# A recommender's two dense layers on one core: the second layer's products one tile later, loads of w1 ahead of waiting loads of w2, and small tables ahead of low parts

## The chip, the cores and the metric

The kernel runs on one core of a Trainium2 chip. The metric is the time of one execution on the device in microseconds (us). Before the change the median of three runs is 1096.52 us (1096.45 to 1097.48). The engines are named as the profile names them: PE multiplies matrices and writes to the banks of PSUM, ACT applies functions, DVE does elementwise work and statistics, POOL gathers rows, and SP's queue issues the DMAs (transfers). Each engine works through its own list of instructions in order and waits on semaphores: counters that other engines raise.

## What is computed

The reference takes 1024 samples. Embeddings of ids are gathered, a session of 30 steps goes through two bidirectional GRU layers, and 15 features of 128 numbers each are put side by side (1920 in all). Then come two dense layers, each behind a normalisation over the batch:

```python
x = _bn(concat, bn_g, bn_b)
h = jax.nn.relu(x @ w1.T + b1)            # 1852 outputs
h = jnp.concatenate([cont_features, h, sum_sq, sq_sum, second, sq_cont, neighbor_prices], axis=1)
h = _bn(h, bn_g, bn_b)
h = jax.nn.relu(h @ w2.T + b2)            # 256 outputs
return jax.nn.sigmoid(h @ wout + bout)
```

## The kernel before, in words

Features lie on the partitions and the 1024 samples along the free axis, in two halves of 512 columns. The GRUs fill the first 780 us or so; the change touches nothing of them. What it touches is the stage of the two dense layers, the last 300 us.

**The first dense layer** makes its 1852 outputs in 15 tiles of 128, numbered m = 0 to 14. I call the work of PE on one of them D1(m): `dense1` (line 656). For each half it runs 11 features times three products (`feature_products`, line 641: each weight and each input is held as a high and a low part, and high x high, high x low and low x high are added up) and three products for the four small-table features (`onehot_products`, line 648). The results of tile m go to PSUM banks 2·(m % 2) and 2·(m % 2) + 1, one for each half. Between the two halves PE runs `table_product` (line 631, called TP here) of the tile after, m + 1: four small products that make the raw table of that tile, in a bank of the other parity. Before it, PE waits until ACT has emptied both banks of that parity (`s_m1e`).

**The second dense layer** adds up 16 input tiles in banks 4 to 7. Its input n = 1 is the tile of other rows (`other`); input n = m + 2 is tile m of the first layer, normalised. I call PE's twelve products for one input D2(n): `dense2` (line 669). They read `y_hi`, `y_lo`, `w2_hi` and `w2_lo`, of each of which there is only one buffer.

**ACT** in each turn of its loop (lines 858 to 863) runs, in this order: `relu1(m)` (two activations, one for each half, from PSUM to `h1`, line 852, then a square root for the deviation, line 836), `split_hi(m + 2)` (the high part of w1's tile, line 764), and `second_high(m + 2)` (line 844), which writes `y_hi` and first waits for `s_m2` of n - 1, that is for the end of D2(m + 1), whose input it overwrites.

**DVE** in each turn (lines 1133 to 1139) runs `normalise(m)` (statistics of both halves of `h1`, some operations on one column, and the scaling of `h1` in place, line 1075), then `second_low(m + 2)` (line 1095: it waits for w2's tile and for D2(m + 1), copies `w2_hi`, waits for `y_hi`, then makes `y_lo`, line 1103, and `w2_lo`, line 1105), `split_lo(m + 2)` (line 1024) and `tables(m + 2)` (line 1077: five steps on the table from TP).

**SP** in each turn (lines 403 to 412) waits until w1's buffer of tile m is used up, loads w1's tile m + 2 into it (line 410), waits for `second_low(m + 2)` and loads w2's tile m + 2 (line 412). Both weights have two buffers, by parity.

PE's order is written out by hand (lines 693 to 707). Short: D1(0); D1(1) with TP(2) and then D2(1) between its halves; then D2(2), D1(2), D2(3), D1(3), and so on to D2(13), D1(13); then D2(14), D1(14), D2(15), D2(16). At the end come the last two activations and the product with `wout` (line 711) and the sigmoid (line 872).

Of the kernel before, what the change touches and what calls it, by code (L numbers as in the profile page):

```python
# [23 lines left out]
MT = 15  # L24
# [58 lines left out]
def rec_kernel(nc, d, out):  # L83
# [5 lines left out]
    with ctx:  # L89
        def sb(name, shape, dt=F32):  # L90
            return ctx.enter_context(nc.sbuf_tensor(name, shape, dt))

        def sem(name):
            return ctx.enter_context(nc.semaphore(name))
# [41 lines left out]
        w2r = sb("w2r", [P, 3, N2])  # L136
        w1r = sb("w1r", [P, 2, FT, P])
# [23 lines left out]
        h1 = sb("h1", [P, 2, B])  # L161
# [91 lines left out]
        s_w1 = [sem(f"w1_loaded{i}") for i in range(2)]  # L253
        s_hi, s_lo = sem("w1_high_part"), sem("w1_low_part")
# [5 lines left out]
        s_tp = sem("table_product")  # L260
        s_tab = sem("table_parts")
        s_yhi, s_ylo = sem("second_input_high_part"), sem("second_input_and_weights_low_parts")
# [4 lines left out]
        s_w2 = [sem(f"w2_loaded{i}") for i in range(3)]  # L267
# [19 lines left out]
        def _(sp):  # L287
# [84 lines left out]
            for q, (l, c, S) in enumerate(ORDER):  # L372
# [23 lines left out]
                if q == AT[1, 0, HALF + 5]:  # L396
# [3 lines left out]
                    sp.dma_start(other[R_NEIGH:R_NEIGH + N_NEIGH, :], d["neigh_T"]).then_inc(s_oth, 16)  # L400
                    sp.dma_start(wout[:], d["wout"]).then_inc(s_oth, 16)
                    sp.dma_start(bout[:], d["bout"]).then_inc(s_oth, 16)
            with sp.Fori(0, MT // 2) as i:
                for u in range(2):
                    m = i * 2 + u

                    sp.wait_ge(s_lo, m + 1)
                    sp.sem_inc(s_tick_sp, 1)
                    sp.wait_ge(s_tp, m + 1)
                    sp.dma_start(w1r[:, u], d["w1"][m + 2]).then_inc(s_w1[u], 16)  # L410
                    sp.wait_ge(s_ylo, m + 3)
                    sp.dma_start(w2r[:, u], d["w2"][:, m + 2]).then_inc(s_w2[u], 16)
            sp.wait_ge(s_w2[1], 16 * (MT // 2 + 1))
            sp.wait_ge(s_ye, 1)
            sp.dma_start(out, y).then_inc(s_out, 16)
# [68 lines left out]
        def _(pe):  # L484
# [4 lines left out]
                             start=True, stop=True).then_inc(s_tabps, 1)  # L489
# [141 lines left out]
            def table_product(par, w_w1, w_m1e, bank=None):  # L631

                bank = 2 * par if bank is None else bank
                pe.wait_ge(s_w1[par], w_w1)
                pe.wait_ge(s_m1e, w_m1e)
                for t in range(NS):
                    last = nc.tensor.matmul(ps[32 * t:32 * t + 32, bank, 0:P], emb_n[:, t, :], w1r[:, par, t, :],
                                            start=True, stop=True, tile_position=(0, 32 * t))
                last.then_inc(s_tp, 1)
# [16 lines left out]
            def dense1(m, par, w_w1, w_m1e, between=None):  # L656

                pe.wait_ge(s_lo, m + 1)
                pe.wait_ge(s_tab, 5 * m + 5)
                for half in range(2):  # L660
                    for k in range(FD):
                        feature_products(par, half, k)
                    onehot_products(par, half)
                    if half == 0:
                        table_product(1 - par, w_w1, w_m1e)
                        if between is not None:
                            between()

            def dense2(n, start=False, stop=False):

                pe.wait_ge(s_ylo, n + 1)
                for w, x in ((w2_lo, y_hi), (w2_hi, y_lo), (w2_hi, y_hi)):
                    for m2 in range(2):
                        for half in range(2):
                            last = nc.tensor.matmul(ps[:, 4 + 2 * m2 + half, :], w[:, m2 * P:(m2 + 1) * P],  # L675
                                                    x[:, half * CW:(half + 1) * CW], start=(start and w is w2_lo),
                                                    stop=(stop and w is w2_hi and x is y_hi), skip_group_check=True)
                last.then_inc(s_m2, 1)
# [15 lines left out]
                onehot_products(0, half)  # L694

            pe.wait_ge(s_sum, 4)
            dense1(1, 1, 32, 4, between=lambda: dense2(1, start=True))
            with pe.Fori(0, MT // 2 - 1) as i:
                for u in range(2):
                    m = i * 2 + u  # L700
                    dense2(m + 2)
                    dense1(m + 2, u, (i + (u + 3) // 2 + 1) * 16, m * 2 + 6)
            dense2(MT - 1)

            dense1(MT - 1, 0, (MT // 2 + 1) * 16, 2 * MT)
            dense2(MT)
            dense2(MT + 1, stop=True)
            pe.wait_ge(s_m2e, 4)
            for half in range(2):
                for m in range(2):  # L710
                    last = nc.tensor.matmul(ps[0:1, half, :], wout[:, m:m + 1], h2[:, m, half * CW:(half + 1) * CW],
                                            start=(m == 0), stop=(m == 1))
# [164 lines left out]
        def _(dve):  # L877
# [176 lines left out]
            def normalise(par, m, src, col, at):  # L1054

                for half in range(2):
                    if m is not None:
                        dve.wait_ge(s_m1e, m * 2 + half + 3)
                    last = V.bn_stats(st2[:, par, half, :], src[:, half * CW:(half + 1) * CW])  # L1059
                last.then_inc(s_bn, 1)  # L1060
                dve.wait_ge(s_bn, at + 1)
                dve.sem_inc(s_tick_dve, 1)
                V.bn_aggr(mv2[:, par, :], st2[:, par].rearrange("p a b -> p (a b)")).then_inc(s_bn, 1)
                dve.wait_ge(s_bn, at + 2)
                V.tensor_scalar(fold2[:, par, 0:1], mv2[:, par, 1:2], EPS, None, ALU.add).then_inc(s_bn, 1)
                dve.wait_ge(s_dev, 1 if m is None else m + 2)
                V.reciprocal(fold2[:, par, 1:2], fold2[:, par, 0:1]).then_inc(s_bn, 1)
                dve.wait_ge(s_bn, at + 4)
                V.tensor_tensor(fold2[:, par, 2:3], fold2[:, par, 1:2], bn2[:, 0, col], ALU.mult).then_inc(s_bn, 1)
                dve.wait_ge(s_bn, at + 5)  # L1070
                V.tensor_tensor(fold2[:, par, 3:4], fold2[:, par, 2:3], mv2[:, par, 0:1], ALU.mult).then_inc(s_bn, 1)
                dve.wait_ge(s_bn, at + 6)
                V.tensor_tensor(fold2[:, par, 4:5], bn2[:, 1, col], fold2[:, par, 3:4], ALU.subtract).then_inc(s_bn, 1)
                dve.wait_ge(s_bn, at + 7)
                V.tensor_scalar(src, src, fold2[:, par, 2:3], fold2[:, par, 4:5], ALU.mult, ALU.add).then_inc(s_norm, 1)

            def tables(m, par, w_m1, bank=None):

                def step(k, ins):
                    ins.then_inc(s_tab, 1)  # L1080
                    dve.wait_ge(s_tab, m * 5 + k)
                    dve.sem_inc(s_tick_dve, 1)

                dve.wait_ge(s_tp, m + 1)
                dve.sem_inc(s_tick_dve, 1)
                if w_m1 is not None:
                    dve.wait_ge(s_m1, w_m1)
                src = ps[:, 2 * par if bank is None else bank, 0:P]
                step(1, V.tensor_copy(tab[:, par, 0, :], src))
                step(2, V.tensor_tensor(tab_rest[:, 0, :], src, tab[:, par, 0, :], ALU.subtract))  # L1090
                step(3, V.tensor_copy(tab[:, par, 1, :], tab_rest[:, 0, :]))
                step(4, V.tensor_tensor(tab_rest[:, 1, :], tab_rest[:, 0, :], tab[:, par, 1, :], ALU.subtract))
                V.tensor_copy(tab[:, par, 2, :], tab_rest[:, 1, :]).then_inc(s_tab, 1)

            def second_low(n, slot, w_w2, src):

                dve.wait_ge(s_w2[slot], w_w2)
                dve.sem_inc(s_tick_dve, 1)
                if not isinstance(n, int) or n > 1:
                    dve.wait_ge(s_m2, n - 1)  # L1100
                V.tensor_copy(w2_hi[:], w2r[:, slot, :]).then_inc(s_w2hi, 1)
                dve.wait_ge(s_yhi, n)
                V.tensor_tensor(y_lo[:], src, y_hi[:], ALU.subtract)
                dve.wait_ge(s_w2hi, n)
                V.tensor_tensor(w2_lo[:], w2r[:, slot, :], w2_hi[:], ALU.subtract).then_inc(s_ylo, 1)
# [27 lines left out]
            with dve.Fori(0, MT // 2) as i:  # L1133
                for u in range(2):
                    m = i * 2 + u
                    normalise(u, m, h1[:, u, :], bass.ds(m, 1), m * 7 + 7)
                    second_low(m + 2, u, (i + 1) * 16, h1[:, u, :])
                    split_lo(m + 2, u, m * 2 + 2)
                    tables(m + 2, u, m * 2 + 2)
            normalise(0, MT - 1, h1[:, 0, :], slice(MT - 1, MT), 7 * MT)  # L1140
            second_low(MT + 1, 0, 16 * (MT // 2 + 1), h1[:, 0, :])

# [106 lines left out]
```

## Time and profile before

| what | value |
|---|---|
| median of 3 runs | 1096.52 us (1096.45 to 1097.48) |
| the profiled execution | 1093.9 us, span 1092.1 us |
| PE busy in the span | 979.3 us (90%) |
| DVE, ACT, POOL busy | 651.5, 485.8, 385.1 us |
| mean granted clock of PE | 0.962 |

The span runs from the first to the last instruction of the profiled execution; that execution was 1.8 us longer than its span and 2.6 us shorter than the median of the three runs. All positions below are us from the start of the span. A granted clock of 1.00 is 2.4 GHz, one of 0.50 is 1.2 GHz.

### The profile page before, as it was taken

What the parts mean: (1) busy time and instruction counts of PE and PEld (TensorE: products, weight loads), DVE (VectorE), ACT (ScalarE), POOL (GpSimd) and SP (SyncE); (2) the same over time, 40 slices, a digit from 0 to 9 for tenths busy, and PEclk for the clock granted to TensorE, in tenths of its full rate; (3) what the DMA queues carried; (4) which work ended last, traced back from release to release, by engine and by line L of the source; (5) the groups of instructions that cost most, each with busy time, mean ns of one, the idle gap of its engine ahead of it and who ended that gap; (6) DMA issues with size and microseconds to landing.
All of it is one profiled execution on the core that took longest, in us unless ns stands there. A gap on an engine that the chain in (4) does not pass through costs nothing.

```text
span 1092.1 us, 14044 instructions
## 1 busy us (share of the span) xinstructions
PE 979.3 (90%) x4995; PEld 435.4 (40%) x5010; DVE 651.5 (60%) x1126; ACT 485.8 (44%) x695; POOL 385.1 (35%) x373
## 2 busy tenths in 40 slices
PE   1578777899999999999998999787899999999996
PEld 0122222233333222332222222122477777777774
DVE  5143343466666678788789989688764344343441
ACT  0143343465555555666565665688521121121212
POOL 6777777777777376566104000000000000000000
PEclk9988888899999999999998999899999999999998
DMA  7998899999998599889553332233112112111110
GB/s 102 97 79 104 70 70 70 99 93 109 121 80 144 106 101 168 107 125 122 144 152 99 101 106 69 77 96 90 44 42 75 49 41 82 41 53 69 41 46 1
DMA packets 46020, 95.11 MB, mean 87 GB/s; under 512 B 14542, under 2 KB 18058, under 8 KB 45964
## 3 DMA queue, kind: packets, MB, share of 16 engines
q0 software_dynamic: 11520, 23.62, 34.3%
q1 hardware_dynamic: 34444, 70.77, 20.4%
q8 instruction: 33, 0.54, 0.2%
q14 instruction: 23, 0.19, 0.1%
HBM read 77.83 MB, written 15.86 MB: 86 GB/s over the span
## 4 chain that ended last, share of the span: by engine, by line
PE 82%; DVE 8%; ACT 4%; SPq 2%; DMA 2%; issue 1%; DVEq 0%; ACTq 0%
PE ps L645 20%; PE ps L541 20%; PE ps L570 10%; PE ps L579 9%; PE ps L544 9%; PE ps L675 4%; PE ps L498 2%; DVE r L988 2%; DVE r L991 2%; ACT r L757 2%; PE ps L550 2%; PE ps L651 2%; DMA xs<-layer_h_T 1%; PE ps L555 1%; DVE h L1002 1%
## 5 line engine op out<-in xcount | busy, mean ns | idle before, releaser
L424 POOL DMA_INDIRECT ring<-in_emb_item,ids_ok x312 | 320.2, 1026 | 120.8 <-issue 87.8
L988 DVE SCALAR_TENSOR_TENSOR r<-ps,bhh,r 128x512 f32<-128x512 f32 x120 | 90.0, 750 | 233.0 <-PE ps L579 231.3
L541 PE MATMUL ps<-XH,wx 128*64 128x512 f32 x432 | 125.6, 710 | 32.3 <-ACT XH L727 30.6
L570 PE MATMUL ps<-h,wh 64*64 64x512 f32 x928 | 131.6, 617 | 22.1 <-DVE h L1002 22.0
L747 ACT ACTIVATE r<-ps,brz 128x512 f32<-128x512 f32 x120 | 82.4, 687 | 149.3 <-PE ps L570 149.3
L645 PE MATMUL ps<-x_hi,w_lo 128*128 128x512 f32 x330 | 130.5, 395 | 0.0
L645 PE MATMUL ps<-x_hi,w_hi 128*128 128x512 f32 x330 | 128.6, 390 | 0.0
L645 PE MATMUL ps<-x_lo,w_hi 128*128 128x512 f32 x330 | 128.4, 389 | 0.0
L541 PE MATMUL ps<-xs,wx 128*64 128x512 f32 x480 | 120.2, 623 | 7.3 <-ACT xs L771 5.3
L579 PE MATMUL ps<-h,wh 64*64 64x512 f32 x464 | 120.6, 597 | 0.0
L757 ACT ACTIVATE r<-r,bih 128x512 f32<-128x512 f32 x120 | 86.5, 721 | 41.2 <-DVE r L991 41.1
L852 ACT ACTIVATE h<-ps,b 128x512 f32<-128x512 f32 x30 | 20.5, 688 | 185.3 <-PE ps L651 150.7
L997 DVE SCALAR_TENSOR_TENSOR r<-z,r 128x512 f32<-128x512 f32 x120 | 84.2, 701 | 7.0 <-ACT r L757 7.0
L1002 DVE TENSOR_TENSOR h<-zh,r 128x512 f32<-128x512 f32 x120 | 85.0, 709 | 4.1
L991 DVE TENSOR_TENSOR r<-r,ps 128x512 f32<-128x512 f32 x120 | 82.4, 687 | 4.1
L749 ACT ACTIVATE z<-ps,brz 64x512 f32<-64x512 f32 x120 | 82.2, 685 | 3.1
L750 ACT ACTIVATE z<-ps,brz 64x512 f32<-64x512 f32 x120 | 81.7, 681 | 1.5
L993 DVE TENSOR_TENSOR zh<-z,h 128x512 f32<-128x512 f32 x116 | 79.4, 684 | 0.0
L727 ACT ACTIVATE XH<-ps 128x512 f32<-128x512 f32 x54 | 31.8, 588 | 96.0 <-PE ps L498 96.0
L1059 DVE BATCH_NORM_STATS2 st<-h 128x6 f32<-128x512 f32 x30 | 20.7, 692 | 86.6 <-ACT h L852 84.8
L541 PEld LDWEIGHTS ps<-XH,wx 128*64 128x64 f32 x432 | 29.5, 152 | 98.9 <-issue 62.3
L645 PEld LDWEIGHTS ps<-x_hi,w_lo 128*128 128x128 f32 x330 | 61.9, 188 | 15.4 <-issue 3.0
(145 smaller groups left out, 1139.4 us busy)
## 6 DMA issues: line engine op xcount, KB each, us to landing
xs<-layer_h_T SPq DMA_DIRECT2D x232, 128.0 KB, 2.8
layer_h_T<-h SPq DMA_DIRECT2D x60, 256.0 KB, 9.7
w1r<-in_w SPq DMA_DIRECT2D x16, 960.0 KB, 4.9
ring<-in_emb_item,ids_ok POOLq DMA_INDIRECT x312, 9.4
act_rows<-small_ids SPq DMA_DIRECT2D x28, 128.0 KB, 9.6
w2r<-in_w SPq DMA_DIRECT2D x17, 128.0 KB, 2.2
E<-in_emb_item,ids_ok POOLq DMA_INDIRECT x32, 6.3
xs<-h SPq DMA_DIRECT2D x4, 128.0 KB, 6.0
```

The source lines that it names most:

```text
L424: pool.indirect_dma_start(dst, None, table, bass.IndirectOffsetOnAxis(ap=idx.bitcast(U32), axis=0)).then_inc(done, 16)
L541: nc.tensor.matmul(ps_rz(q, bank)[rows, :], wx[l][:, f, gate, :], x[f], start=True, stop=False, skip_group_check=True)
L544: last = nc.tensor.matmul(ps_xn(q)[f * H:(f + 1) * H, :], wx[l][:, f, 2, :], x[f], start=True, stop=(l == 1), skip_group_check=True)
L570: last = nc.tensor.matmul(ps_rz(q, bank)[rows, :], wh[l][f * H:(f + 1) * H, 0, gate * H:(gate + 1) * H], old[f * H:(f + 1) * H, :], start= ...
L579: last = nc.tensor.matmul(ps[rows, PS_HN, :], wh[l][rows, 1, rows], old[rows, :], start=True, stop=True, skip_group_check=True)
L645: nc.tensor.matmul(bank, w[:, par, k, :], x[:, k, cols], start=(k == 0 and w is w_lo), stop=False, skip_group_check=True)
L747: nc.scalar.activation(r[:, c, :], ps_rz(q, 0), ACT.Sigmoid, bias=brz[:, l, 0:1]).then_inc(s_r[c], 1)
L757: nc.scalar.activation(n[:, c, :], r[:, c, :], ACT.Tanh, bias=bih[:, l, 2:3]).then_inc(s_n[c], 1)
L988: V.scalar_tensor_tensor(r[:, c, :], ps[:, PS_HN, :], bhh[:, l, 2:3], r[:, c, :], ALU.add, ALU.mult)\
L991: V.tensor_tensor(r[:, c, :], r[:, c, :], ps_xn(q), ALU.add).then_inc(s_t2[c], 1)
L997: V.scalar_tensor_tensor(n[:, c, :], z[:, c, :], 1.0, n[:, c, :], ALU.subtract, ALU.mult)\
L1002: V.tensor_tensor(h[:, c, M % 4, :], zh[:, c, :], n[:, c, :], ALU.subtract).then_inc(s_h[c], 1)
```

## The change

PE's order: D2(1) moves from D1(1) to between the halves of D1(2), where it stands ahead of TP(3) and not behind it; in the loop D2(m + 2) is followed by D1(m + 3) and no longer by D1(m + 2). So the order becomes D1(0), D1(1), D1(2) with D2(1) and TP(3) between its halves, D2(2), D1(3), D2(3), D1(4), up to D2(13), D1(14), and then D2(14), D2(15), D2(16). The number of products is the same. SP loads w1's tile m + 3 ahead of its wait for `second_low(m + 2)`, and 14 tiles of each weight are loaded as before. DVE runs `split_lo` and `tables` ahead of `second_low` in each turn. ACT's program is not changed.

```diff
@@ sync @@
-            with sp.Fori(0, MT // 2) as i:
+            sp.wait_ge(s_lo, 1)
+            sp.wait_ge(s_tp, 1)
+            sp.dma_start(w1r[:, 0], d["w1"][2]).then_inc(s_w1[0], 16)
+            with sp.Fori(0, MT // 2 - 1) as i:
                 for u in range(2):
                     m = i * 2 + u
 
-                    sp.wait_ge(s_lo, m + 1)
+                    sp.wait_ge(s_lo, m + 2)
                     sp.sem_inc(s_tick_sp, 1)
-                    sp.wait_ge(s_tp, m + 1)
-                    sp.dma_start(w1r[:, u], d["w1"][m + 2]).then_inc(s_w1[u], 16)
+                    sp.wait_ge(s_tp, m + 2)
+                    sp.dma_start(w1r[:, 1 - u], d["w1"][m + 3]).then_inc(s_w1[1 - u], 16)
                     sp.wait_ge(s_ylo, m + 3)
                     sp.dma_start(w2r[:, u], d["w2"][:, m + 2]).then_inc(s_w2[u], 16)
+            sp.wait_ge(s_lo, MT - 1)
+            sp.wait_ge(s_tp, MT - 1)
+            sp.dma_start(w1r[:, 1], d["w1"][MT]).then_inc(s_w1[1], 16)
+            for u in range(2):
+                sp.wait_ge(s_ylo, MT + u)
+                sp.dma_start(w2r[:, u], d["w2"][:, MT - 1 + u]).then_inc(s_w2[u], 16)
@@ tensor: dense1 @@
                     if half == 0:
-                        table_product(1 - par, w_w1, w_m1e)
                         if between is not None:
                             between()
+                        table_product(1 - par, w_w1, w_m1e)
@@ tensor @@
-            dense1(1, 1, 32, 4, between=lambda: dense2(1, start=True))
+            dense1(1, 1, 32, 4)
+            dense1(2, 0, 32, 6, between=lambda: dense2(1, start=True))
             with pe.Fori(0, MT // 2 - 1) as i:
                 for u in range(2):
-                    m = i * 2 + u
-                    dense2(m + 2)
-                    dense1(m + 2, u, (i + (u + 3) // 2 + 1) * 16, m * 2 + 6)
+                    dense2(i * 2 + u + 2)
+                    dense1(i * 2 + u + 3, 1 - u, (i + (u + 4) // 2 + 1) * 16, (i * 2 + u + 3) * 2 + 2)
             dense2(MT - 1)
-
-            dense1(MT - 1, 0, (MT // 2 + 1) * 16, 2 * MT)
             dense2(MT)
             dense2(MT + 1, stop=True)
@@ vector @@
                     normalise(u, m, h1[:, u, :], bass.ds(m, 1), m * 7 + 7)
-                    second_low(m + 2, u, (i + 1) * 16, h1[:, u, :])
                     split_lo(m + 2, u, m * 2 + 2)
                     tables(m + 2, u, m * 2 + 2)
+                    second_low(m + 2, u, (i + 1) * 16, h1[:, u, :])
```

## Rows read from the trace of the kernel before

**Rows 1.** The page: busy time of each engine, share of the span, instructions.

```profile
PE 979.3 (90%) x4995; PEld 435.4 (40%) x5010; DVE 651.5 (60%) x1126; ACT 485.8 (44%) x695; POOL 385.1 (35%) x373
```

**Rows 2.** Windows, dense stage: stretch, us, busy of each engine, granted clock, DMA share, GB/s.

```profile
850.00:900.00 50.00, 49.78 (x231) 38.81 (x232) 18.82 (x46) 11.11 (x14) 0.00 (x0) 1.00 0.13 45
```

**Rows 3.** All waits of PE from 780 us: total us, times, longest.

```profile
PE ps L675 <- DVE w_lo L1105: 4.0, 1, 4.0
PE ps L711 <- ACT h L869: 2.5, 1, 2.5
PE ps L637 <- DVE tab L1093: 2.0, 1, 2.0
```

**Rows 4.** The chain of waits, dense stage, one period: start us, us, what.

```profile
835.15 2.76 PE ps L675 x12
837.91 7.48 PE ps L645 x33
...
846.41 7.72 PE ps L645 x33
...
854.80 2.77 PE ps L675 x12
```

**Rows 5.** The chain of waits, end of D1(0) and middle of D1(1).

```profile
787.52 7.02 PE ps L645 x30
...
804.04 0.36 PE ps L637 x8
804.40 2.96 PE ps L675 x12
```

**Rows 6.** ACT in order of time, around D1(1): start, us, operation [idle before, releaser].

```profile
800.69 1.27 ACT L852 ACTIVATE h<-ps,b 128x512 f32<-128x512 f32 x2
...
804.19 1.38 ACT L764 ACTIVATE w_hi<-w1r 128x1408 fp32r<-128x1408 f32 x1
807.40 1.06 ACT L844 ACTIVATE y_hi<-h 128x1024 fp32r<-128x1024 f32 x1 [1.82 <-PE ps L675]
808.37 0.67 ACT L852 ACTIVATE h<-ps,b 128x512 f32<-128x512 f32 x1
```

**Rows 7.** DVE in order of time, around D1(1).

```profile
802.17 1.28 DVE L1059 BATCH_NORM_STATS2 st<-h 128x6 f32<-128x512 f32 x2
...
805.27 0.81 DVE L1075 TENSOR_SCALAR h<-h,fold 128x1024 f32<-128x1024 f32 x1
...
809.97 1.61 DVE L1024 TENSOR_TENSOR w_lo<-w1r,w_hi 128x1408 fp32r<-128x1408 f32 x1
...
813.32 0.23 DVE L1093 CAST tab<-tab_rest 128x128 bf16<-128x128 f32 x1
```

**Rows 8.** The page, DMA issues: count, KB each, median us to landing.

```profile
w1r<-in_w SPq DMA_DIRECT2D x16, 960.0 KB, 4.9
```

**Rows 9.** The chain of waits at the end of the span.

```profile
1070.25 0.68 PE ps L651 x3
...
1074.97 1.06 ACT y_hi L844
...
1077.67 5.50 PE ps L675 x12
1083.20 2.43 ACT h L869 x4
```

**Rows 10.** PE in order of time: the last group of D2(15).

```profile
1072.60 1.08 PE L675 MATMUL ps<-y_hi,w_hi 128*128 128x512 f32 x4
```

**Rows 11.** PE in order of time in the GRU stage: groups behind a wait.

```profile
172.58 3.50 PE L541 MATMUL ps<-XH,wx 128*64 128x512 f32 x8 [2.30 <-ACT XH L727]
...
191.19 1.94 PE L541 MATMUL ps<-XH,wx 128*64 128x512 f32 x8 [1.74 <-DVE r L991]
...
529.86 2.83 PE L541 MATMUL ps<-xs,wx 128*64 128x512 f32 x8 [2.66 <-ACT xs L771]
```

**Rows 12.** Windows at the end of the span, columns as in rows 2.

```profile
1080.00:1090.00 10.00, 6.75 (x16) 2.54 (x14) 0.00 (x0) 4.40 (x6) 0.00 (x0) 0.81 0.00 0
```

## The prediction

> **What bounds the kernel now.** The page comes first: PE is busy for 90% of the span, the next engine for 60% [rows 1]. In the windows of the dense stage PE is busy for 49.78 of 50 us at a granted clock of 1.00, and DVE and ACT for 19 and 11 us [rows 2]. The chain of waits there is PE alone: D2 takes 2.76 us, a half of D1 7.48 us (7.72 us behind TP) besides its three small-table products, and from one D2 to the next pass 854.80 - 835.15 = 19.65 us [rows 4]. The list of PE's waits is what decides: from 780 us on there are three, of 4.0, 2.5 and 2.0 us [rows 3]. Not one lies inside the fifteen tiles' steady run. The 4.0 us are ahead of D2(16), the 2.5 us ahead of the product with `wout`, the 2.0 us in D1(0). So more slack for D2's input in the steady run can buy nothing. Only the way in and the way out can change, and there the order of the products and the single buffers count.
>
> **What stays.** PE has the same products, SP the same 14 loads of each weight, ACT the same program. In steady run, count from the end of D2(m + 1): ACT makes `y_hi` (1.06 us) and both halves of `relu1(m + 1)`, DVE ends `second_low` at about 2.7 us, `normalise` at 6.6 (3.91 us, from 802.17 to 805.27 + 0.81), `split_lo` at 8.2 (1.61 us), and `tables` (1.97 us, from 809.97 + 1.61 to 813.32 + 0.23) [rows 6, 7], which now must wait for TP at about 8.5, at 10.5 us. D1(m + 3) starts at 19.6 us: 9 us of margin. `second_low` waits for D2 and is 14 us ahead of its use. What stands behind the longer wait of `second_high` on ACT is `relu1` and `split_hi`, which the sum above has in it. SP's load of w1's tile lands in 4.9 us [rows 8]; it is now kept by the turn before's wait for w2's buffer, which ends at 2.7 us too, and by TP of half a tile later, and its first reader comes over half a period after. I cost SP's edit and DVE's swap at nothing: their cover is PE's 19.65 us, and without it each would cost its 2 to 5 us. The bounds for all the steady run are plus and minus 0.1 us a tile, some 1.2 us, since matmuls may meet other engines' accesses.
>
> **The way in.** Up to 804.40 (end of TP(2)) nothing changes [rows 5]. Then D1(1)'s second half follows at once, 7.72 + 0.68 (the small-table products, [rows 4, 9]): 812.80. Is D1(2)'s input there? `normalise(0)` ends at 806.08, and with `second_low` behind them `split_lo(2)` and `tables(2)` end at 806.08 + 1.61 + 1.97 = 809.66 [rows 7]: yes, by 3.1 us; without the swap on DVE `second_low(2)` would wait for D2(1), and D2(1) for D1(2): PE and DVE would block each other. D1(2)'s first half: 7.48 + 0.68, to 820.96. D2(1): 2.76, to 823.72. Now PE comes to TP(3), which waits until ACT has emptied both banks of tile 1. ACT's order is `second_high(2)`, then `relu1(1)`, and `second_high(2)` waits for D2(1). In the rows of before the same order shows: D1(1)'s first half was complete at 804.0, yet its activation ran at 808.37, behind `y_hi` at 807.40, which had waited for D2(1) [rows 6]. So `y_hi` starts at 823.76, the activations at 824.73 (0.97 later, [rows 6]) and end 1.27 later, at 826.00, and TP(3) starts at 826.05: **a new stall of 2.33 us**. The Trainium skill has the rule behind it: by "TensorE: Matmul & The Clock Gate" (Part 1, engine queue depths) ScalarE and VectorE are strict FIFO. If ACT could take the ready activation first, the stall would be nil; by that rule and by the row it can't.
>
> TP(3), the second half (7.72 + 0.68) and D2(2) end at 826.45, 834.85 and 837.61. DVE's `tables(3)` ends at 823.76 + 2.66 + 3.91 + 1.61 + 1.97 = 833.9, in time. Before, D1(3) started at 837.91 [rows 4]: the stall eats the D2 that was put off, and 0.3 us are left. One D2 of 2.76 us is still to be done.
>
> **The way out.** Before, D1(14) ends at 1070.93, D2(15) at 1073.68 [rows 9, 10]; now D1(14) ends at 1070.63, and D2(14) at 1073.39. The wish would be that D2(15) follows at once and fills the old wait of 4.0 us. It can't: there is one `y_hi`, one `y_lo` and one pair of `w2` parts, and they are written only when D2(14) has ended. From `y_hi`'s start to PE's start are 1077.67 - 1074.97 = 2.70 us [rows 9], and 0.04 from PE's end to `y_hi`'s start. So D2(15) starts at 1076.13, after 2.74 us of idling. `relu1(14)` stands behind `second_high(15)` on ACT, and `normalise(14)` behind `second_low(15)` on DVE: it starts at 1076.1, takes 3.91 us, `y_hi(16)` starts at 1080.1, D2(16) at 1082.8. Before it started at 1077.67. At full clock D2(15) would end at 1078.9 and D2(16) at 1085.55, against 1083.17 before: plus 2.4 us.
>
> **The clock.** D2(16) took 5.50 us before, twice the 2.76 of the others [rows 4, 9], behind 4.0 us of idling, and the granted clock of that stretch is 0.81, so 1.2 GHz for part of it [rows 12]. The new waits are shorter, 2.3, 2.7 and 2.3 to 3.9 us, and for such waits the near rows are in the GRU stage: eight products behind 2.30 us took 3.50 us (nine such groups lie between 100 and 183 us), behind 2.66 us 2.83 us, behind 1.74 us 1.94 us [rows 11]. So a wait of this length costs 0.9 to 1.6 us, behind 1.7 us nothing, and behind 4.0 us 2.74. I take 1.6 for D2(15), since nine of the rows have it, and 2.2 for D2(16), midway between 1.6 and 2.74 as its wait is between; for the stall at TP(3) I take 0, because matmuls fill the time before it to the last and in the row with 2.0 us, in D1(0), the next 30 products took 7.02 us, 0.234 each, at full clock [rows 3, 5]. Bounds for each: 0 and 2.74, and 1.6 for the way in. D2(15) then ends at 1076.13 + 2.76 + 1.6 = 1080.5, `y_hi(16)` starts at 1080.55, D2(16) at 1083.25 and ends at 1083.25 + 2.76 + 2.2 = 1088.2: **5.0 us later than before**. The rest is unchanged. The profiled execution would go from 1093.9 to 1098.9; the median of the runs is 2.6 us above it, so 1101.5.
>
> **Rivals.** (1) *The clock stays at 2.4 GHz behind the shorter waits*: plus 2.4 us, 1098.9. For it: the waits are all shorter than the 4.0 us. Against: rows 11. 15%. (2) *The clock falls at each of the three waits and stays low through both D2*: D2(15) ends at 1081.6, D2(16) starts at 1084.4 and ends at 1089.9, plus 6.7, and 1.6 on the way in: plus 8.3, 1104.8. For it: the nine groups, and the 5.50 us. Against: the 2.0 us of D1(0) without a cost. 17%. The Trainium skill's page "TensorE: Matmul & The Clock Gate" (HAM oscillation) describes this pattern: bursts with waits between them start at half rate each time. (3) *The slower half is slow because ACT's and DVE's accesses meet it*: 7.72 against 7.48 us; those of `relu1` now fall in the other half. Were 0.24 us of each of 13 tiles gained and none lost, 5.0 would come down to 1.9, 1098.4, within the bound. Against: the half of D1(0) behind TP is slow as well (0.234 each), where no `relu1` runs. 6%. (4) *Faster*: D2(15) follows D2(14) with no wait, at 1073.39, PE's activity runs to 1076.1, D2(16) has its input at 1070.63 + 6.74 = 1077.37 and runs at full clock, to 1080.1: minus 3.0, 1093.5. It decides at the wait of `second_high(15)` for D2(14); if `y_hi` was free there, this would be it. The code and the 1.82 us that ACT idled for D2(1) [rows 6] say that it is not. 4%.
>
> **The numbers.** The forecast has 58%. A measurement can tell about 0.2%, 2.2 us, from no change. Rival 4 alone is faster: 4%. Within: rival 3 and the low edge of rival 1, 8%. Slower: 88%. The range starts below rivals 1 and 3 at 1098.4 and ends just above rival 2, at 1105.0, which leaves out rival 4 and an even lower clock.
>
> **What would show it.** After the change PE's waits from 780 us on would be: 2.0 in D1(0), 2.3 at line 637 released by ACT's activations (line 852), about 2.7 ahead of D2(15) and 2.3 to 3.9 ahead of D2(16), both at line 675, and 2.5 at line 711; the period stays 19.65 us. D1(14) ends at the old time within 0.5 us. It is wrong if D2(14) and D2(15) follow each other without a wait, if there is no wait at TP(3), or if the period moves by over 0.1 us.

## The result, and the profile after

The changed kernel takes 1101.8 us (median of 5 runs, 1101.52 to 1102.75) against 1096.66 us for the kernel before (median of 5, 1096.45 to 1097.68): a ratio of 1.0046, with a 95% interval of 1.0031 to 1.0061. It is slower by 5.1 us; the forecast was 1101.5. The profiled execution took 1101.8 us with a span of 1100.0 us. That is 7.9 us more than the span shown of before, which was one of before's shorter executions.

First, all waits of PE from 780 us on in the changed kernel (line 684 is what was 675, 646 is 637, 718 is 711):

```profile
PE ps L684 <- DVE w_lo L1112: 5.5, 2, 2.7
PE ps L718 <- ACT h L876: 2.5, 1, 2.5
PE ps L646 <- ACT h L859: 2.4, 1, 2.4
PE ps L646 <- DVE tab L1100: 1.9, 1, 1.9
```

In place of one wait of 4.0 us [rows 3] there are three: 2.4 us at TP(3), and 2.7 us each ahead of D2(15) and D2(16). The others stay. Next, the chain of waits from the first half of D1(2) on:

```profile
820.55 0.66 PE ps L660 x3
821.22 2.78 PE ps L684 x12
...
824.98 1.26 ACT h L859 x2
826.24 0.14 issue
826.37 0.43 PE ps L646 x8
826.80 9.30 PE ps L654 x33
```

D2(1) ends at 824.0, and TP(3) starts at 826.37. The second half of D1(2) takes 9.30 us, where such a half takes 7.72 [rows 4]. ACT in order of time says what stood in the way of TP(3):

```profile
824.02 1.06 ACT L851 ACTIVATE y_hi<-h 128x1024 fp32r<-128x1024 f32 x1 [19.79 <-PE ps L684]
824.98 1.25 ACT L859 ACTIVATE h<-ps,b 128x512 f32<-128x512 f32 x2
```

The windows' row over that half (columns as in [rows 2]) says why it is slow:

```profile
826.40:836.10 9.70, 9.70 (x41) 7.50 (x43) 6.05 (x16) 1.47 (x2) 0.00 (x0) 0.82 0.34 117
```

ACT idled 19.79 us for D2(1), though the first half of tile 1 had been complete since 804.3; the two activations that TP(3) needs stood behind `y_hi`. The granted clock of the half is 0.82 on average, that is 1.2 GHz for a part of it. Then the chain of waits in the steady run, one period:

```profile
876.06 2.76 PE ps L684 x12
878.82 7.48 PE ps L654 x33
...
887.32 7.72 PE ps L654 x33
...
895.70 2.77 PE ps L684 x12
```

And the same chain at the end of the span:

```profile
1071.86 0.66 PE ps L660 x3
1072.52 2.78 PE ps L684 x12
...
1078.03 4.25 PE ps L684 x12
...
1085.01 4.38 PE ps L684 x12
...
1091.88 5.30 PE ps L718 x8
```

The period is 895.70 - 876.06 = 19.64 us, as before [rows 4]. D1(14) ends at 1072.52. D2(14) follows at once, D2(15) starts 5.51 us from D1(14)'s end and D2(16) 12.49 us from it, where before it started 6.74 us from it [rows 9]. D2(15), D2(16) and the product with `wout` each run in part at 1.2 GHz. PE in order of time shows how D2(15) does: it starts at full clock and slows down while it runs.

```profile
1078.03 1.20 PE L684 MATMUL ps<-y_hi,w_lo 128*128 128x512 f32 x4 [2.74 <-DVE w_lo L1112]
1079.06 1.50 PE L684 MATMUL ps<-y_lo,w_hi 128*128 128x512 f32 x4
1080.36 1.91 PE L684 MATMUL ps<-y_hi,w_hi 128*128 128x512 f32 x4
```

The granted clock is 1.00 from 1078 to 1079 us, 0.76 in the next microsecond and 0.50 from 1080 to 1082. Ahead of D2(16) of before it had fallen already in the wait (0.95 from 1076 to 1077 us, 0.50 from 1077 to 1078, where PE starts at 1077.67). That D2(16) ran wholly at 1.2 GHz, in 5.50 us [rows 9], and in the execution shown the product with `wout` ran at full clock (3.61 us).

### The profile page after: what moved, and what is told of

Read it like the earlier page. It is cut to its first block, busy times and chain, and to the rows that moved or that the text cites. A ratio compares the mean times of both kernels' runs of the same rounds, so it can differ in the third digit from the quotient of the medians.

```text
span 1100.0 us, 14019 instructions
## 1 busy us (share of the span) xinstructions
PE 981.3 (89%) x4995; PEld 437.4 (40%) x5010; DVE 651.0 (59%) x1126; ACT 482.4 (44%) x695; POOL 381.8 (35%) x373
## 4 chain that ended last, share of the span: by engine, by line
PE 83%; DVE 8%; ACT 4%; SPq 2%; issue 2%; DMA 1%; DVEq 0%; ACTq 0%
PE ps L550 20%; PE ps L654 20%; PE ps L579 11%; PE ps L588 9%; PE ps L553 8%; PE ps L684 4%; PE ps L507 2%; DVE r L995 2%; DVE r L998 2%; ACT r L764 2%; PE ps L559 2%; PE ps L660 2%; DVE h L1009 1%; PE ps L564 1%; DVE r L1004 1%
## 5 line engine op out<-in xcount | busy, mean ns | idle before, releaser
L851 ACT ACTIVATE y_hi<-h 128x1024 fp32r<-128x1024 f32 x15 | 15.9, 1060 | 196.4 <-PE ps L684 196.4
L1108 DVE CAST w_hi<-w2r 128x256 fp32r<-128x256 f32 x16 | 4.7, 294 | 131.4 <-PE ps L684 131.4
```

## The experiments

To read them I cut the stage into three pieces, each taken from that execution's chain of waits: **(a)** from the start of TP(1) to the start of D1(1); **(b)** from there to the end of D1(14); **(c)** from there to the end of the product with `wout`. What comes ahead of TP(1) is the GRU work and the first six features of D1(0), which the change does not touch; TP(1) started between 783.8 and 787.6 us in the ten profiles that have it at this place. All times in us; the ratio is to the kernel before as run beside the kernel.

| kernel | median | ratio (95%) | a | b | c |
|---|---|---|---|---|---|
| before, profile shown | 1096.66 | | 8.76 | 275.08 | 18.35 |
| changed | 1101.80 | 1.0046 (1.0031 to 1.0061) | 10.35 | 276.42 | 24.66 |
| before again | 1095.52 | 1.0001 (0.9989 to 1.0013) | 10.35 | 275.08 | 19.89 |
| old PE order | 1096.45 | 1.0006 (0.9995 to 1.0017) | 10.31 | 275.08 | 19.91 |
| front back | 1096.43 | 1.0004 (0.9993 to 1.0016) | 10.32 | 272.37 | 23.48 |
| end back | 1099.83 | 1.0028 (1.0016 to 1.0040) | 10.35 | 279.19 | 19.16 |
| two buffers | 1089.96 | 0.9941 (0.9927 to 0.9956) | 10.33 | 272.38 | 15.92 |
| two buffers, old order | 1095.81 | 0.9999 (0.9988 to 1.0010) | 10.35 | 275.08 | 19.89 |
| waits filled | 1092.09 | 0.9956 (0.9942 to 0.9970) | 10.35 | 275.07 | 15.92 |
| two buffers, late table | 1086.22 | 0.9908 (0.9894 to 0.9923) | none | 272.55 | 15.94 |
| the same with filled waits | 1085.70 | 0.9910 (0.9896 to 0.9924) | none | 272.53 | 15.92 |
| changed with filled waits | 1096.96 | 1.0012 (1.0001 to 1.0024) | 10.34 | 274.87 | 21.05 |

Of the 7.9 us between the two spans, 1.59 lie in a, 1.34 in b and 6.31 in c, and TP(1) started 1.34 us earlier. Piece b of "changed" and of the kernels with its order in the tiles' run holds one D2 (2.76 us) less than before's and piece c one more; "end back" has it in b again.

**Before again.** The same kernel, for how far two executions differ.

> The kernel before once more, for how far one execution differs from another. Before's profiled execution took 1093.9 us and its median 1096.66. If the granted clock's falls differ from execution to execution (theory), a new profile shows other falls: a fall in the first tile of the first dense layer or in the product with wout costs some 1.6 us each, and its span differs by about that. If only the GRU stage differs (rival), the stage from the first layer's tile 1 on takes the same time as in the profile shown to within 0.3 us. Time: within 0.1% of 1096.7 either way.

The median is 1095.52, 0.1 us under what I gave, beside 1096.72 for the same kernel run beside it: two medians of one kernel can differ by 1.2 us. Its profile differs from the one shown in two groups of the dense stage, both in the chain of waits:

```profile
786.14 8.56 PE ps L645 x30
...
1085.68 5.30 PE ps L711 x8
```

They took 7.02 us [rows 5] and 3.61 us in the profile shown. Piece b is the same to 0.01 us, and D2(16) took 5.35 us and not 5.50. So D1(0) behind its wait of 2.0 us, and the product with `wout` behind its 2.5 us, run at full clock in some profiles and lose 1.5 and 1.7 us in others. I should have taken neither as fixed. The profile shown of before had both at full clock, which is most of why the spans differ by 7.9 us and the medians by 5.1 only. For D1(0) it is the exception: of the ten profiles with this wait of some 2 us, nine have 8.5 to 8.6 us and it alone 7.02. Both theories had a part: the GRU stage moved as well, by 1.4 us, with a granted clock of 0.66 from 700 to 710 us in the profile shown and 0.83 in this one; but the rival's claim that the stage from tile 1 on repeats does not hold for its end.

**Old PE order.** The changed kernel with lines 693 to 707 and the order of `between` as before; SP's and DVE's edits stay.

```diff
-            dense1(1, 1, 32, 4)
-            dense1(2, 0, 32, 6, between=lambda: dense2(1, start=True))
+            dense1(1, 1, 32, 4, between=lambda: dense2(1, start=True))
...
-                    dense2(i * 2 + u + 2)
-                    dense1(i * 2 + u + 3, 1 - u, (i + (u + 4) // 2 + 1) * 16, (i * 2 + u + 3) * 2 + 2)
+                    m = i * 2 + u
+                    dense2(m + 2)
+                    dense1(m + 2, u, (i + (u + 3) // 2 + 1) * 16, m * 2 + 6)
```

> The changed kernel with PE's order of before; SP's and DVE's edits stay. Theory (all of the 5 us comes from PE's order): 1096.7 us, within 0.5. Rival (the loads of w1 ahead of w2, or the tables ahead of the low parts, cost part): 1098 or more, with waits of PE inside the tiles' run, at line 675's like (the second layer's products) for the low parts, which now come later by the wait for the table product.

1096.45 us, and piece b is 275.08 to the hundredth. SP's and DVE's edits cost and gain nothing that can be told; the 5 us are PE's order.

**Front back.** D2(1) alone goes back between the halves of D1(1).

```diff
-            dense1(1, 1, 32, 4)
-            dense1(2, 0, 32, 6, between=lambda: dense2(1, start=True))
+            dense1(1, 1, 32, 4, between=lambda: dense2(1, start=True))
+            dense1(2, 0, 32, 6)
```

> The changed kernel, but D2(1) is back between the halves of D1(1). The wait of 2.4 us at TP(3) goes, since the high part of input 2 no longer has to wait for D2(1) ahead of the activations of tile 1. Theory: minus 2.4 us, and minus up to 1.6 more in executions in which the clock fell behind that wait: 1097.8 to 1099.4. Rival (the wait has another cause, such as w1's load or the low parts of tile 2): the wait stays and the time with it, 1101.8.

The wait at TP(3) is gone and piece b is 4.05 us shorter, 2.4 for the wait and 1.6 for the clock behind it. That is the theory. But the median fell by 5.4 us, to 1096.43, below the interval I gave. The rest is in piece c. PE in order of time:

```profile
1072.01 1.20 PE L684 MATMUL ps<-y_hi,w_lo 128*128 128x512 f32 x4 [2.74 <-DVE w_lo L1112]
...
1073.96 1.07 PE L684 MATMUL ps<-y_hi,w_hi 128*128 128x512 f32 x4
1078.38 2.07 PE L684 MATMUL ps<-y_hi,w_lo 128*128 128x512 f32 x4 [3.36 <-DVE w_lo L1112]
...
1086.38 3.59 PE L718 MATMUL ps<-h,wout 128*1 128x512 f32 x8 [2.51 <-ACT h L876]
```

Behind the same wait of 2.74 us D2(15) runs wholly at full clock here: its last four products took 1.07 us, where they took 1.91 in the changed kernel (the first four took 1.20 us in both). The product with `wout` is at full clock too; D2(16) is the slow one, with 5.50 us. Why the low clock meets other groups here is not shown. It is no chance of this one execution: all twelve of this kernel have a mean granted clock of 0.963, all twelve of "old PE order" 0.961.

**End back.** D2(14) runs between the halves of D1(14); the way in is that of the change.

```diff
-            dense2(MT - 1)
...
+            dense2(MT - 2)
+            dense1(MT - 1, 0, (MT // 2 + 1) * 16, 2 * MT, between=lambda: dense2(MT - 1))
             dense2(MT)
```

> The changed kernel, but D2(14) runs between the halves of D1(14) and not behind it. Then the second of the two waits of 2.74 us at the end goes and the one ahead of D2(16) is 4.0 us again, as before. At full clock the end is shorter by 2.4 us. Theory: 1098 to 1100 us, by how the clock falls in the end's waits (before, D2(16) ran wholly at 1.2 GHz; in the changed kernel D2(15) and D2(16) each in part, and the product with wout too). Rival (the two shorter waits are no dearer than the one long wait): 1101.5 or more.

1099.83 us. The wait ahead of D2(16) is 4.0 us once more and no other D2 waits at the end; piece b is before's plus 4.11, nearly all of it the wait of 2.4 us and the 1.6 us of the clock behind it (that half took 9.30 us here as well). So the new order on the way in costs by itself 3.1 us in the medians (1099.83 against 1096.72, the kernel before beside it).

**Two buffers.** The changed kernel with a second buffer each for `y_hi`, `y_lo`, `w2_hi` and `w2_lo`, by parity b of the input. `s_m2` starts at 1, so the same wait for n - 1 is now met when D2(n - 2) has ended; DVE's and PE's lines are changed alike.

```diff
-                if not isinstance(n, int) or n > 1:
+                if not isinstance(n, int) or n > 2:
                     act.wait_ge(s_m2, n - 1)
-                nc.scalar.activation(y_hi[:], src, ACT.Copy).then_inc(s_yhi, 1)
+                nc.scalar.activation(y_hi[b][:], src, ACT.Copy).then_inc(s_yhi, 1)
...
+            V.memset(prime[:, 12:13], 0.0).then_inc(s_m2, 1)
```

> The changed kernel with two buffers each, by parity of the input, for the high and low parts of the second layer's input and of w2, so that input n waits for D2(n - 2) and no longer for D2(n - 1). Theory (the single buffers are what turned the lag into waits): no wait at TP(3), D2(15) right behind D2(14), one wait of 1.2 us ahead of D2(16), which starts at 6.7 us from the end of D1(14) as before, while one D2 less stands ahead of D1(14)'s end. That is 2.8 us less than before, and up to 2.7 us more where D2(16) runs at full clock: 1091.0 to 1093.9. Rival (something else makes the waits): they stay, 1101.8.

1089.96 us, 1 us under the interval, beside a kernel before of 1095.6 us (1.1 us less than the one beside the first four experiments): a ratio of 0.9941. PE's waits from 780 us on:

```profile
PE ps L721 <- ACT h L879: 2.5, 1, 2.5
PE ps L649 <- DVE tab L1104: 2.0, 1, 2.0
PE ps L687 <- DVE w_lo L1116: 1.3, 1, 1.3
```

The chain of waits at the end of the same kernel:

```profile
1068.69 0.68 PE ps L663 x3
...
1076.13 3.05 PE ps L687 x12
...
1081.68 3.61 PE ps L721 x8
```

No wait at TP(3), none ahead of D2(15), and D2(16) starts 6.76 us from D1(14)'s end, with two D2 in between, and runs at full clock in 3.05 us: behind a wait a D2 takes 0.3 us more than the 2.76 of the steady run even at full clock. The waits of the change were made by the single buffers.

**Two buffers, old order.** The control: the buffers without the lag. The edit is shown against "two buffers".

```diff
-            dense1(2, 0, 32, 6, between=lambda: dense2(1, 1, start=True))
+            dense1(1, 1, 32, 4, between=lambda: dense2(1, 1, start=True))
...
-                    dense2(i * 2 + u + 2, u)
...
+                    dense2(m + 2, u)
+                    dense1(m + 2, u, (i + (u + 3) // 2 + 1) * 16, m * 2 + 6)
```

> Two buffers as above, but PE's order of before. Theory: 1096.7 us, within 0.7, since before had no wait for these buffers on PE's way; only the two together gain. Rival (the two buffers alone gain, the lag nothing): 1093 or less.

1095.81 us beside 1095.6: nothing (0.2 us under the interval I gave, which counted from 1096.7). The lag without the buffers loses 5 us, the buffers without the lag gain nothing, both together gain 5.6 us.

**Waits filled.** The kernel before, with products added in two of its waits: 15 ahead of D2(16), 9 ahead of the product with `wout`. Their results are not read.

```diff
+            for k in range(15):
+                nc.tensor.matmul(ps[:, 3, :], w_hi[:, 0, k % FD, :], x_hi[:, k % FD, 0:CW], start=True, stop=True,
+                                 skip_group_check=True)
             dense2(MT + 1, stop=True)
```

> The kernel before, with 15 added products of 128x512 ahead of D2(16) and 9 ahead of the product with wout. They read parts of x and w1 and write bank 3, which is not read again; the output's computation is unchanged. They take 3.4 and 2.0 us of waits of 4.0 and 2.5 us, so they delay nothing. Theory (1.2 GHz behind the wait costs D2(16) 2.7 us, and the product with wout 1.7 us in executions in which the clock falls there): D2(16) in 2.8 us, 2.7 to 4.4 us less than before, 1092.3 to 1094.0. Rival (D2(16) is slow for another reason, such as its low parts' accesses): no change, 1096.7.

1092.09 us, a ratio of 0.9956, 0.2 us under the interval I gave. In its chain of waits the two groups that followed the waits are

```profile
1078.25 3.05 PE ps L675 x12
...
1083.80 3.61 PE ps L717 x8
```

where they were 5.50 or 5.35, and 3.61 or 5.30. D2(16) starts 6.76 us from D1(14)'s end, as before, so the added products delayed nothing. More work on PE makes the kernel 3.5 us faster: the price of the clock at the end of the kernel before, shown by itself (by piece c it is 19.89 - 15.92, 4.0 us, against before again).

**Two buffers, late table.** As two buffers, and TP(1) stands behind feature 8 of D1(0).

```diff
-                if k == 5:
+                if k == 8:
                     pe.wait_ge(s_tab, 5)
                     table_product(1, 16, 2)
```

> As e5_two_buffers, and in D1(0) TP(1) stands behind feature 8 and not behind feature 5, so that PE does not wait 2.0 us there for the tables of tile 0. Theory: 2.0 us less than e5_two_buffers, and 1.6 less again in the executions in which the clock fell behind that wait: 1087.4 to 1091.9. Rival (the session feature's chain, which D1(0) needs for its last feature, is the bound there): as e5_two_buffers.

1086.22 us, 3.7 us below two buffers as the theory has it (2.0 and 1.6), and 1.2 us under the interval, as two buffers was under its own. The list of PE's waits in the stage has two left:

```profile
PE ps L721 <- ACT h L879: 2.5, 1, 2.5
PE ps L687 <- DVE w_lo L1116: 1.3, 1, 1.3
```

The wait of 2.0 us in D1(0) is gone, and no product of D1(0) there is at 1.2 GHz. This kernel beats before and after, with a ratio of 0.9908 (0.9894 to 0.9923).

**The same with filled waits.** The late table's kernel with added products as in waits filled.

```diff
+            for k in range(4):
+                nc.tensor.matmul(ps[:, 3, :], w_hi[:, 0, k % FD, :], x_hi[:, k % FD, 0:CW], start=True, stop=True,
+                                 skip_group_check=True)
             dense2(MT + 1, 0, stop=True)
+            for k in range(9):
...
             pe.wait_ge(s_m2e, 4)
```

> As e8_two_buffers_late_table, with 4 added products ahead of D2(16) (wait of 1.3 us) and 9 ahead of the product with wout (2.5 us), as in e7_filled_waits. Theory (with short waits the clock mostly stays up already): within 0.2% of e8_two_buffers_late_table, 1084.5 to 1086.5 us. Rival (the clock still falls in the waits in most executions of it): 1.7 us or more below it.

1085.70 us, ratio 0.9910 (0.9896 to 0.9924) beside its own kernel before: no difference that can be told. There was nothing to win: in the late table's own profile D2(16) behind 1.3 us and the product with `wout` behind 2.5 us are at full clock already, in 3.07 and 3.61 us. The wait of 2.5 us by itself does not bring the clock down. In the nine profiles with that wait unfilled, the product took 3.61 us where the clock did not change within D2(16) ahead of it (3.05, 3.07 or 5.50 us) and 5.30 or 5.31 us where it did (4.38, 4.62 and 5.33 to 5.37 us). No run shows why.

**The changed kernel with filled waits.** Added products of the same kind in four of its waits; those at TP(3) write bank 1.

```diff
+                dense2(1, start=True)
+                for k in range(9):
...
+            for k in range(11):
...
             dense2(MT)
+            for k in range(14):
...
             dense2(MT + 1, stop=True)
+            for k in range(9):
...
             pe.wait_ge(s_m2e, 4)
```

> The changed kernel with its waits filled by added products whose results are not read: 9 at TP(3), 11 ahead of D2(15), 14 ahead of D2(16), 9 ahead of the product with wout. They are shorter than the waits. Theory (at full clock the change costs 2.4 us, the rest of the 5 us is the clock's): 2.4 us above e7_filled_waits, 1094.5, and all D2 in 2.8 to 3.1 us. Rival (the waits alone cost the 5 us): 1097 or more.

1096.96 us beside a kernel before of 1095.35: ratio 1.0012 (1.0001 to 1.0024). In the chain of waits all from TP(3) on is at full clock (D1(0), whose wait was not filled, still took 8.56 us):

```profile
1069.33 2.78 PE ps L684 x12
...
1081.22 3.05 PE ps L684 x12
...
1086.77 3.61 PE ps L734 x8
```

But it is not 2.4 us above "waits filled", and the median is the rival's 1097 and not the theory's 1094.5. By the ratios it is 1.0012 - 0.9956 = 0.56%, 6.1 us, and by the pieces (b 274.87, c 21.05, against 275.07 and 15.92) 4.9 us. So the rival is right on what the order costs: with no low clock in these groups on either side it is some 5 us. The theory's 2.4 us, which the prediction has too, compare the changed order at full clock with before's D2(16) at 1.2 GHz. With full clock on both sides D2(16) starts 1081.22 - 1069.33 = 11.89 us from D1(14)'s end in place of 6.76, which is 5.13, and 0.2 come off b. That the clock costs time of its own (waits filled) stands; but it costs about as much before the change as after.

## Why the prediction was right

The steps held: a new wait at TP(3), one ahead of D2(15), and a shorter one ahead of D2(16), each where it was forecast and within 0.1 us of the length that the sum gave it. That 1101.5 and 1101.8 lie 0.3 us apart is in part luck, as the clock's terms show below.

**What bounds it** held: the period stayed 19.64 us and no wait came up inside the tiles' run. Extra slack there was worth nothing.

**What stays** held: old PE order shows SP's and DVE's edits at nothing, as costed. The bound of 1.2 us for the steady run was not needed. From D1(3)'s start to D1(14)'s end are 1072.52 - 839.53 = 232.99 us, against 233.02 before.

**The way in.** Forecast: a wait of 2.33 us at TP(3), because `relu1(1)` stands behind `second_high(2)`, and DVE in time with `tables(3)`. Measured: 2.4 us, released by ACT's activations, with the order on ACT as forecast. Two buffers, which frees `second_high(2)`, removes it; so does front back.

**The way out.** Forecast: D2(15) starts 5.50 us from D1(14)'s end. Measured 5.51. D2(16) was put at 12.6 us from it and started at 12.49. The wish of rival 4, D2(15) right behind D2(14), came true only with two buffers, and then gave 5.6 us and not 3.0: the stall on the way in, which rival 4 had kept, was gone too, and the product with `wout` ran at full clock.

**The clock** is the term that was mis-sized, in three places that partly cancel. I took 0 for the stall at TP(3), from the row of D1(0) with full clock behind 2.0 us; it was 1.6 in both profiles that have this stall unfilled. I took 1.6 for D2(15), and against 2.76 it was 1.5, though only 0.6 of that reached the end: from D2(15)'s start to `y_hi(16)` were 1082.30 - 1078.03 = 4.27 us, and 3.67 with D2(15) at full clock (front back, and the last kernel), where `normalise(14)` on DVE sets it. I took 2.2 more for D2(16) than 2.76 and it was 1.6. Of both, and of the 2.74 us that I read as the clock's price in before's D2(16), some 0.3 us are not the clock's, since a D2 behind a wait takes 3.05 us at full clock (two buffers, waits filled). The product with `wout`, counted as unchanged, ran slow by 1.7, but so it did in before again. The prediction went from the profile to the median by adding 2.6 us, without saying what they were; before again shows that the slow D1(0) and the slow product, which the profile shown lacked, are 3.2 us.

Against the profile of before again the pieces b and c grow by 276.42 - 275.08 and 24.66 - 19.89, in sum 6.1 us; 4.9 of them are order, from the pair with filled waits, and 1.2 the clock's balance. The forecast had 5.1 and -0.1. The medians say 5.1 for both together, and 6.1 lies within the interval of their ratio (3.4 to 6.7 us). The prediction's words "at full clock plus 2.4 us" hide the split: they set a D2(16) at full clock against one at 1.2 GHz, and 5.13 us of order is the change with the clock the same on both sides.

**Rival 1** (the clock stays up) and **rival 2** (it falls at each wait) were each partly so: behind each wait of the changed kernel's profile the clock was low for a while, but for no more than 1.6 us at each D2, and in front back it stayed up behind the first 2.74 us. **Rival 3** is refuted for `relu1`: the half behind TP is still the slow one, 7.72 against 7.48 us, though both of `relu1`'s activations now run in the other half (at 840.53 us in the half from 839.53). By the Trainium skill's page "TensorE: Matmul & The Clock Gate" (HAM oscillation) every burst behind a wait in its example starts at the low clock. D2(16) of before did (0.50 as PE started), D2(15) of the changed kernel did not: its first four products were at full clock and the later ones slow. The same page's statement (Part 1, engine queue depths) that ScalarE's queue is strict FIFO is what the 19.79 us of idling before `y_hi` show.

What stays open: what decides whether the low clock comes behind a wait of 2.0 to 2.7 us. No run here controls it. The mean granted clocks on record say that it goes more by the kernel than by the execution: of 79 executions of the kernel before in the experiments (the ten of before again with them) 75 have 0.961, three 0.962, as the profile shown has, and one 0.964. (Such a mean can hide low stretches that cancel: the profile shown had less of them in the dense stage and more in the GRU stage.) A loss of 1.6 us moves this mean by 0.0015 (an estimate: 3.2 us at half clock in 1094). So the low clock is not what spreads the runs of the kernel before from 1092.6 to 1099.4 us: at the same 0.961 their spans go from 1091.7 to 1096.5 us. Where that spread arises no trace here settles; between two profiles it was the GRU stage by 1.4 us.

## What to carry to other kernels

Before a product is put off by a turn, ask which wait of its engine it would fill, and count the buffers on its way: with a single buffer, putting off the reader puts off the next writer, and everything that stands behind the writer on an engine that works in order. Deeper lag and a second buffer are one change; alone the lag lost 0.5% here and the buffer gained nothing (1.0046 and 0.9999), both together gained 0.6% (0.9941). And price the clock by the pair: compare full clock with full clock, and take a second profile before a group's clock counts as fixed: the one profile of before was the exception in D1(0).

## What was not expected of the hardware

24 added products at the end made the kernel before 3.5 us faster (ratio 0.9956). Two profiles of one kernel differed by 1.5 us in D1(0) (8.56 against 7.02) and by 1.7 us in the product with `wout` (5.30 against 3.61), while 275.08 us of the stage between repeated to the hundredth. And behind a wait of the same 2.74 us the first four products took 1.20 us in two kernels, but the last four of that D2 took 1.07 us in one (front back) and 1.91 us in the other (the changed one): the clock can fall a microsecond or more after PE has started again.
